# A transformer layer with attention and 32 routed experts: head groups paired, and 24 expert tiles placed into the last batch's routing

## Chip, cores and metric

One core of a Trainium2 chip runs the whole layer in one launch. The metric is the device time in microseconds. The kernel before took 908.1 us (median of three runs, 907.49 to 908.64).

## What is computed

x has 16 batches of 512 tokens with 128 features. Cut to what matters:

```
sa, ca, ga, sb, cb, gb = split(silu(c) @ wmod)          # per batch, ga and gb kept away from 0
h = layernorm(x) * (1 + ca) + sa
q, k = rms_norm per head of h @ Wq.T, h @ Wk.T;  v = h @ Wv.T     # 16 heads of 8
x = x + ga * (softmax(q k^T / sqrt(8)) v) @ Wo.T
h = layernorm(x) * (1 + cb) + sb
e = argmax(h @ gate_w);  s = sigmoid(max(h @ gate_w))   # one of 32 experts per token
routed = (silu(h*s @ G[e]) * (h*s @ U[e])) @ D[e]       # 128 -> 256 -> 128
shared = (silu(h @ sg) * (h @ su)) @ sd
out = x + gb * (shared + routed)
```

## The kernel before

Each engine has its own program, written out by hand; engines meet by semaphores alone. Work on a batch has three letters in the code: a_* prepares it (layer norm, q, k and v, their norms, the fp16 stacks of heads), unmarked functions are its attention, and c_* what follows (output projection, second layer norm, routing, shared experts). In `attend`, which each engine runs once per batch, the attention of batch b is interleaved with a_* of batch b+1 and c_* of batch b-1. PE and ACT count 32 slots in it, one per pair of heads and token tile; lists such as OUT_SLOTS say at which slot a piece stands. DVE and POOL have their pieces in a fixed order.

In a slot PE makes the scores of a pair of heads (L1255, 32 pairs), ACT exponentiates them (L546), and after every second slot `values` (L1266) multiplies four heads' probabilities with vx: per head 8 columns of v and a column of ones, 16 columns in all, into 16 rows of a PSUM bank pv. Four head groups follow each other in a batch. For each, `evacuate` copies the bank to SBUF (ACT, L570), `transpose_o` transposes it back (PE, four transposes, L1274), and `normalise` divides by the sum of the ones (DVE, a reciprocal L798 and a product L800). `a_copy_qkv` puts new values into vx (L720); `c_ffn_act` makes the gelu-like product of the shared experts (L890, L893), and PE transposes the stacks (L764 on DVE, L1216 on PE).

The routing counts each expert's tokens and finds each token's place in a DRAM table, in which every expert has a region; `c_scatter` writes the token rows there. When all 16 batches are routed, PE and DVE make a table of tiles (128 rows of one expert each) out of the counts. A tile is loaded by SP (L409), transposed (L1429), multiplied with gate and up weights (L1443), activated, transposed (L1450), multiplied with the down weights (L1459), multiplied with the gate gb, added to the residual and scattered to the output by POOL (L517). 64 tiles are written out, more run in a loop; 80 run here. The down weights share SBUF with the probabilities and stacks (`arena`), so SP loads them behind the last scores and values:

```
sp.wait_ge(scores_done, NB * PAIRS)
load_down(0, E // 2)
sp.wait_ge(pv_done, NB * QUADS)
load_down(E // 2, E)
```

PE waits for them (down_w_in), the table and the last shared result just ahead of the first tile. All of x is loaded at the start (x_first, x_second, x_rest). SP's queue also holds the loads of the modulation rows: `load_mod_c(b)` in `attend`, which waits until c_* of the batch before is done (c_z, c_rows).

Of the kernel before, what the change touches and what calls it, by code (L numbers as in the profile page):

```python
# [39 lines left out]
QUADS = G * T  # L40
E, I = 32, 256
# [7 lines left out]
TABLE = TILES + R  # L49
ROW = 3 * D + 4  # L50
# [35 lines left out]
def layer(nc, x, Wq, Wk, Wv, Wo, qn_w, kn_w, gate_w, sg_w, su_w, sd_w, rg_w, ru_w, rd_w, c, wmod, out):  # L86
    ctx = ExitStack()
    with ctx:
# [3 lines left out]
        def sem(name):  # L92
# [8 lines left out]
        z = sb("z", [128, NB * T, D])  # L101
        wgu = sb("wgu", [128, E, 2 * I])
        arena = sb("arena", [128, E * IK * D])
        wd = arena[:, :].rearrange("p (e k d) -> p e k d", e=E, k=IK)
        qk_words = 2 * G * N // 2
        qks = [arena[:, p * qk_words:(p + 1) * qk_words].bitcast(F16).rearrange("p (s g n) -> p s g n", s=2, g=G)
               for p in range(2)]
        NP = 4
        probs = [arena[:, 2 * qk_words + i * 2 * N:2 * qk_words + (i + 1) * 2 * N] for i in range(NP)]
        wmod_sb = arena[:, 2 * qk_words:2 * qk_words + 6 * D]  # L110
# [22 lines left out]
        wraw = arena[:, 2 * qk_words + 6 * D:2 * qk_words + 10 * D].rearrange("p (w d) -> p w d", w=4)  # L133
# [30 lines left out]
        stack = sb("stack", [128, 2, T, H, 32], F16)  # L164
        vx = [sb(f"vx{p}", [128, T, H, 16]) for p in range(2)]
        oT = [sb(f"oT{i}", [128, N]) for i in range(2)]
        rec = sb("rec", [128, 2, T, HG])
# [33 lines left out]
        e_start = sb("e_start", [E, 1])  # L201
        begun = sb("begun", [E, TABLE])
# [14 lines left out]
        stack_words = stack[:, :, :, :, :].rearrange("p s t h c -> p (s t h c)").bitcast(F32)  # L217
        mx = [stack_words[:, i * ROW:(i + 1) * ROW] for i in range(R - 3)] + [
            hT[:, 0:ROW], h_a[:, :, :].rearrange("p t d -> p (t d)")[:, 0:ROW],
            vx[0][:, :, :, :].rearrange("p t h c -> p (t h c)")[:, 0:ROW]]  # L220
# [11 lines left out]
        m_y_bank = [ps_a, ps_c]  # L232


        w_in, c_in, x_first, x_second, x_rest, w_rest, exp_w_in, down_w_in = map(
            sem, ("w_in", "c_in", "x_first", "x_second", "x_rest", "w_rest", "exp_w_in", "down_w_in"))
# [19 lines left out]
        c_ffn_ps, c_tanh, c_ffn, c_down, c_z, c_sum, z_mul, z_last = map(  # L256
            sem, ("c_ffn_ps", "c_tanh", "c_ffn", "c_down", "c_z", "c_sum", "z_mul", "z_last"))

        t_const, t_ps, t_step, pad_out = map(sem, ("t_const", "t_ps", "t_step", "pad_out"))
        t_skip, t_skip_ps = map(sem, ("t_skip", "t_skip_ps"))  # L260
        m_in = [sem(f"m_in{i}") for i in range(R)]
# [15 lines left out]
        EVACUATE_SLOTS = (11, 17, 28, 34)  # L277
        OUT_SLOTS = (14, 20, 30, 36)
# [9 lines left out]
        FFN_BANKS = (sc[0][:, 0:N], sc[0][:, N:], sc[1][:, 0:N], sc[1][:, N:])  # L288
        AHEAD = 3
        SURE = TOKENS // 128  # L290
        TABLE_STEPS = 16
# [8 lines left out]

        def row_of(b):
            if b.reg is None:
                return slice(b.add, b.add + 1)
            return bass.ds(b.at(1, 0), 1)

        def heads_of(t, side):

            return qk[:, t, side * D:(side + 1) * D].rearrange("p (h d) -> p h d", d=DH)

# [32 lines left out]
        def _(sp):  # L342
# [27 lines left out]
            sp.dma_start(z[:, 2 * T:, :], x[2:].rearrange("b (t p) d -> p (b t) d", p=128)).then_inc(x_rest, 16)  # L370
# [28 lines left out]

            sp.wait_ge(t_step, TABLE_STEPS)  # L400
            first_rows = [tile_row(Step(r)) for r in range(AHEAD)]
            sp.wait_ge(pad_out, PADS_OUT)
            sp.wait_ge(c_scat, 16 * T * NB)

            def load_tile(t, r, row=None):
                at = tile_row(t) if row is None else row
# [4 lines left out]
            for n in range(SURE):  # L411
                load_tile(Step(n), n % R, first_rows[n] if n < AHEAD else None)
# [8 lines left out]
        def _(pool):  # L421
# [57 lines left out]
            def c_scatter(b):  # L479
                pool.wait_ge(c_place, b.at(4, 4))  # L480
                pool.wait_ge(c_rows, b.at(3, 3))
                if b.add < NB - 1:
                    pool.wait_ge(c_z, b.at(2, 2))
                alone(pool)
                for t in range(T):
                    if b.add == NB - 1:
                        pool.wait_ge(z_last, t + 1)
                        alone(pool)
# [18 lines left out]
            c_rstd_h(b)  # L507
            c_make_rows(b)
            c_scatter(b)


# [9 lines left out]
            for n in range(SURE):  # L521
                scatter_tile(Step(n), n % R)
# [8 lines left out]
        def _(act):  # L531
# [34 lines left out]
            def evacuate(b, g):  # L566

                act.wait_ge(pv_done, b.at(QUADS, (g + 1) * T))
                need(act, o_ps, b.at(G, g - 1))
                nc.scalar.copy(oT[g % 2][:, :], pv[g % 2][:, :]).then_inc(pv_evac, 1)  # L570
# [6 lines left out]
            def c_ffn_tanh(b, j, banks=ONE_BANK):  # L577
                act.wait_ge(c_ffn_ps, b.at(FFN_STEPS, j + 1))
                if banks is FFN_BANKS:
                    act.wait_ge(c_ffn, b.at(C_FFN, max(0, 2 * j - 2)))  # L580
                nc.scalar.activation(ffn_t[:, j % 2, :], banks[j % len(banks)][:, 0:N // 2], ACT.Tanh, scale=0.5)\
                    .then_inc(c_tanh, 1)
# [5 lines left out]
            def attend(b, p, later, first):  # L588
                for s in range(PAIRS):
# [9 lines left out]
                    if not first:  # L599
# [3 lines left out]
                        if s == EVACUATE_SLOTS[G - 1] - PAIRS:  # L603
# [905 lines left out]
```

## Time and profile before

| | |
|---|---|
| median of three runs | 908.1 us |
| the profiled execution | 910.04 us, span 908.2 us |
| mean granted TensorE clock | 0.966 |
| busy: PE, DVE, ACT, POOL | 93%, 69%, 75%, 25% |
| attention of 16 batches | to about 721 us |
| routing of the last batch, table, first tile load | to about 757 us |
| expert tiles | to the end |

All times below are microseconds from the start of the profiled execution's span. PE is TensorE's matmuls, PEld its weight loads, DVE the vector engine, ACT the scalar engine, SP the engine that issues most transfers (SPq its queue). A clock of 1.00 is 2.4 GHz and one of 0.50 is 1.2 GHz. A row `x4` stands for four instructions in sequence; its duration reaches from the first's start to the last's end. Matmuls in sequence overlap, so the distance from one start to the next is what each costs.

### The profile page before, as it was taken

The numbers are of one execution on the slowest core, as the hardware profiler recorded it, in microseconds if no ns is written. First come the engines' busy times: TensorE is split into PE (matmuls) and PEld (weight loads), VectorE is DVE, ScalarE is ACT, GpSimd is POOL, SyncE is SP. The second block draws the span as 40 slices with busy tenths as digits, with TensorE's granted clock in tenths as the row PEclk, the third lists the DMA queues.
The fourth block names the chain that finished last, engine by engine and source line by source line (L and its number), as shares of the span: only waits on it lengthen the run. The fifth ranks groups of instructions, "written<-read, shape, count | busy, mean of one in ns | idle before, by whom it ended". The sixth has DMA issues, their size and how long they took to land.

```text
span 908.2 us, 18704 instructions
## 1 busy us (share of the span) xinstructions
PE 841.7 (93%) x5753; PEld 387.0 (43%) x5754; DVE 630.8 (69%) x2207; ACT 682.6 (75%) x1124; POOL 223.3 (25%) x297
## 2 busy tenths in 40 slices
PE   4599999999999999999999999999999857999994
PEld 2223434343434443434443434434343344666662
DVE  7555959686867777686859595968673464666763
ACT  1398988888898988897979798888889603666652
POOL 2000121212213030303121212121211222565653
PEclk8599999999999999999999999999999967999998
DMA  3996010101001010101010101010100244555551
GB/s 101 327 303 196 2 53 2 54 11 45 30 25 48 9 54 1 54 1 54 1 54 1 54 1 54 1 54 1 48 20 31 92 149 132 155 156 150 158 143 39
DMA packets 42113, 65.05 MB, mean 72 GB/s; under 512 B 5038, under 2 KB 31815, under 8 KB 42000
## 3 DMA queue, kind: packets, MB, share of 16 engines
q1 hardware_dynamic: 35168, 46.32, 18.1%
q0 software_dynamic: 6656, 16.93, 5.2%
q8 instruction: 58, 0.95, 0.4%
q14 instruction: 55, 0.45, 0.2%
q10 hardware_dynamic: 176, 0.40, 0.1%
HBM read 40.11 MB, written 24.56 MB: 71 GB/s over the span
## 4 chain that ended last, share of the span: by engine, by line
PE 76%; DVE 14%; issue 4%; ACT 2%; DMA 1%; SPq 1%; POOL 0%; DVEq 0%; POOLq 0%; ACTq 0%
PE pv L1266 21%; PE sc L1255 13%; PE sc L1443 7%; PE ps_a L1200 5%; DVE stack L764 4%; PE ps_c L1339 3%; PE pv L1274 3%; PE ps_a L1216 3%; PE ps_a L1330 2%; PE ps_a L1331 2%; PE ps_c L1459 2%; PE ps_c L1300 2%; PE ps_a L1459 2%; PE pv L1450 2%; DVE ffn_t L890 2%
## 5 line engine op out<-in xcount | busy, mean ns | idle before, releaser
L546 ACT ACTIVATE arena<-sc 128x1024 f32<-128x1024 f32 x512 | 511.4, 1036 | 95.9 <-PE sc L1255 95.9
L1266 PE MATMUL pv<-arena,vx 128*16 128x512 f32 x2048 | 270.8, 601 | 0.3 <-ACT arena L546 0.2
L1255 PE MATMUL sc<-arena 32*128 32x512 f16 x1024 | 182.5, 387 | 5.4 <-ACT arena L546 3.6
L1255 PEld LDWEIGHTS sc<-arena 32*128 32x128 f16 x1024 | 45.4, 91 | 219.4 <-issue 127.1
L517 POOL DMA_INDIRECT out<-o_tok,m_id x80 | 78.7, 984 | 69.5 <-issue 40.1
L1443 PE MATMUL sc<-wgu,qk_sq 128*128 x160 | 84.2, 609 | 0.3 <-DVE qk L1120 0.3
L489 POOL DMA_INDIRECT expert_rows<-rows,place_i x64 | 64.0, 1000 | 76.5 <-DVE rows L902 51.3
L628 ACT ACTIVATE qk<-sc 128x256 f32<-128x256 f32 x80 | 30.7, 384 | 50.4 <-PE sc L1443 50.4
L1114 DVE SCALAR_TENSOR_TENSOR qk<-qk,sc 128x256 f32<-128x256 f32 x80 | 33.7, 421 | 49.5 <-ACT qk L628 49.4
L718 DVE TENSOR_TENSOR qk<-ps_a,wn_all 128x256 f32<-128x256 f32 x61 | 25.8, 422 | 60.1 <-ACT qk_sq L551 60.1
L473 POOL TENSOR_SCALAR score<-score 128x4 f32<-128x4 f32 x16 | 5.2, 324 | 221.1 <-ACT score L575 221.1
L1266 PEld LDWEIGHTS pv<-arena,vx 128*16 128x16 f32 x2048 | 33.4, 94 | 59.5 <-issue 38.2
L1200 PE MATMUL ps_a<-wT,hT 128*128 128x384 f32 x122 | 56.9, 549 | 0.8 <-DVE hT L713 0.8
L461 POOL TENSOR_SCALAR rstd_c<-mv_c 128x4 f32<-128x4 f32 x16 | 3.8, 236 | 189.0 <-DVE mv_c L825 189.0
L798 DVE RECIPROCAL rec<-pv 128x16 f32<-128x16 f32 x64 | 16.2, 253 | 40.4 <-PE pv L1274 40.4
L1216 PE MATMUL ps_a<-ident_h,stack 128*128 128x128 f16 x368 | 28.6, 221 | 16.8 <-DVE stack L764 10.4
L764 DVE TENSOR_TENSOR stack<-qk,stack 128x128 f16<-128x128 f32 x128 | 39.0, 377 | 3.8 <-ACT stack L558 3.8
L1330 PE MATMUL ps_a<-tT,sg_sb 128*128 128x256 f32 x120 | 41.3, 426 | 0.2
L1450 PEld LDWEIGHTS pv<-ident,qk 128*128 128x128 f32 x160 | 22.4, 141 | 43.0 <-issue 30.9
L1274 PE MATMUL pv<-ident,oT 128*128 128x128 f32 x256 | 39.6, 277 | 0.7 <-ACT oT L570 0.7
L570 ACT COPY oT<-pv 128x512 f32<-128x512 f32 x64 | 38.3, 598 | 1.2 <-PE pv L1266 1.2
L771 DVE COPY arena<-ps_a 128x1024 f16<-128x1024 f16 x46 | 31.5, 684 | 8.3 <-PE ps_a L1216 8.3
(239 smaller groups left out, 1374.7 us busy)
## 6 DMA issues: line engine op xcount, KB each, us to landing
stack<-expert_rows SPq DMA_DIRECT2D x51, 194.0 KB
expert_rows<-tmp_c SPq DMA_DIRECT2D x2, 3104.0 KB, 24.8
mod_c<-mod_rows SPq DMA_DIRECT2D x16, 256.0 KB
wgu<-in_L_ffn_routed_gate_w SPq DMA_DIRECT2D x1, 4096.0 KB, 24.2
wgu<-in_L_ffn_routed_up_w SPq DMA_DIRECT2D x1, 4096.0 KB, 35.4
hT<-expert_rows SPq DMA_DIRECT2D x10, 194.0 KB
h_a<-expert_rows SPq DMA_DIRECT2D x10, 194.0 KB
vx<-expert_rows SPq DMA_DIRECT2D x10, 194.0 KB
```

The lines of the kernel that those rows point to most:

```text
L489: pl.indirect_dma_start(rows_dram, bass.IndirectOffsetOnAxis(place_i[:, t:t + 1].bitcast(U32), 0), rows[:, t, :], None).then_inc(c_scat, 16)
L517: pl.indirect_dma_start(out_rows, bass.IndirectOffsetOnAxis(m_id[r][:, :].bitcast(U32), 0), m_y[r % RY], None, bounds_check=TOKENS - 1, oo ...
L546: nc.scalar.activation(probs[s % NP], sc[s % 2][:, :], ACT.Exp, scale=c_reg).then_inc(exp_done, 1)
L764: last = v.tensor_tensor(stack[:, side, t, :, k * DH:(k + 1) * DH], heads_of(t, side), stack[:, side, t, :, 0:DH], ALU.subtract)
L1200: te.matmul(banks[t % len(banks)][:, 0:3 * D], hT[:, t * 128:(t + 1) * 128], wT[:, 0:3, :].rearrange("p w d -> p (w d)"), start=True, stop ...
L1216: last = te.transpose(ps[:, side, g, :], stack[:, side, t, g * HG:(g + 1) * HG, :] .rearrange("p h c -> p (h c)"), ident_h[:, :])
L1255: last = te.matmul(sc[s % 2][:, n * N:(n + 1) * N], qks[p][q, 1, g, t * 128:(t + 1) * 128], qks[p][q, 0, g, :], start=True, stop=True)
L1266: last = te.matmul(pv[g % 2][32 * j:32 * j + 16, :], vx[p][:, t, g * HG + j, :], probs[(2 * u + j // 2) % NP][:, j % 2 * N:(j % 2 + 1) * N ...
L1274: last = te.transpose(pv[g % 2][:, t * 128:(t + 1) * 128], oT[g % 2][:, t * 128:(t + 1) * 128], ident[:, :])
L1330: te.matmul(ps[:, 0:N // 2], sg_sb[:, k * 128:(k + 1) * 128], tokens, start=True, stop=True)
L1443: te.matmul(sc[r % 2][:, 0:2 * I], m_xT[r % 2][:, :], wgu[:, expert(r), :].rearrange("p o i -> p (o i)"), start=True, stop=True).then_inc( ...
L1450: last = te.transpose(pv[1][:, k * 128:(k + 1) * 128], m_h[r % 2][:, k * 128:(k + 1) * 128], ident[:, :])
```

## The change

Head groups are paired: a bank pv now takes the heads of two groups. vx has 32 columns per head; an even group's head has its values in columns 0 to 7 and its ones in 16, an odd one's in 8 to 15 and 17, and all else is zero. So two groups accumulate into one bank, in different rows, and evacuate, transpose_o and normalise run twice per batch instead of four times. x is no longer kept whole: z is a ring of four batches, and SP loads x of batch b+3 in batch b. The down weights get their own SBUF, shared with the stacks, the even batches' heads and vx.

In the last batch, PE and DVE list 24 full expert tiles from the counts of the first 14 batches (early_*). The tile loop then starts right behind the attention, and the pieces of the last batch's routing stand at numbered tiles in it (O_TILE, V_NORM, S_TANH, ... for PE, DVE, ACT). The table of the other tiles is made at tiles 15 to 20, and SP waits for it and for all scatters ahead of tile 24.

```diff
-        z = sb("z", [128, NB * T, D])
+        z = sb("z", [128, ZB * T, D])
-        EVACUATE_SLOTS = (11, 17, 28, 34)
-        OUT_SLOTS = (14, 20, 30, 36)
+        EVACUATE_SLOTS = (17, 34)
+        OUT_SLOTS = (20, 36)
+        EARLY_TABLE_SLOTS = (1, 5, 10)
+        O_TILE, OT_TILE, PROJECT_TILE, H_TILE, LOGITS_TILE, COUNT_TILE, DOWNS_TILE = 0, 1, 2, 8, 9, 13, 15
+        FFN_TILES = (9, 12, 13, 14)
+        TABLE_TILES = (15, 16, 18, 18)
+        V_NORM, V_OT, V_RESIDUAL, V_CENTER, V_MODULATE, V_ROUTE, V_PLACE, V_SHARED = 1, 1, 3, 5, 7, 10, 13, 16
...
+            def load_x(b):
+                sp.wait_ge(c_z, b.at(2, 2 - 2 * ZB))
+                sp.dma_start(z[:, z_of(b), :], x[b.add].rearrange("(t p) d -> p t d", p=128)).then_inc(x_more, 16)
...
                 load_mod_c(b)
+                if not first and b.add + ZB - 1 < NB:
+                    load_x(b.plus(ZB - 1))
...
-            sp.wait_ge(scores_done, NB * PAIRS)
+            sp.wait_ge(scores_done, (NB - 1) * PAIRS + 1)
+            sp.wait_ge(pv_done, (NB - 1) * QUADS)
+            sp.wait_ge(c_x1, NB - 1)
             load_down(0, E // 2)
-            sp.wait_ge(pv_done, NB * QUADS)
             load_down(E // 2, E)
...
-            sp.wait_ge(t_step, TABLE_STEPS)
             sp.wait_ge(pad_out, PADS_OUT)
-            sp.wait_ge(c_scat, 16 * T * NB)
+            sp.wait_ge(f_step, EARLY_STEPS)
+            sp.wait_ge(c_scat, 16 * T * EARLY_BATCHES)
             for n in range(SURE):
+                if n == EARLY:
+                    sp.wait_ge(t_step, TABLE_STEPS)
+                    sp.wait_ge(c_scat, 16 * T * NB)
+                load_tile(Step(n), n % R)
...
+            v.memset(skipped[:, :], 0.0)
             for p in range(2):
-                v.memset(vx[p][:, :, :, DH:], 0.0).then_inc(dve_const, 1)
+                v.memset(vx[p][:, :, :, :], 0.0).then_inc(dve_const, 1)
...
-                v.tensor_copy(vx[p][:, t, :, 0:DH], ps[:, 2 * D:3 * D].rearrange("p (h d) -> p h d", h=H)).then_inc(a_qkv, 1)
+                for odd in range(2):
+                    last = v.tensor_copy(vx_heads(p, slice(t, t + 1), odd)[:, 0, :, :, odd * DH:(odd + 1) * DH],
+                                         values_in[:, :, odd])
+                last.then_inc(a_qkv, 1)
...
                 if later:
                     a_inverse_rms(nxt)
-                normalise(b, 0)
...
                 if not first:
                     c_ffn_act(prev, 3)
-                normalise(b, 1)
+                normalise(b, 0)
...
-                    last = te.matmul(pv[g % 2][32 * j:32 * j + 16, :], vx[p][:, t, g * HG + j, :],
+                    last = te.matmul(pv[g // 2][32 * j:32 * j + 32, :], vx[p][:, t, g * HG + j, :],
                                      probs[(2 * u + j // 2) % NP][:, j % 2 * N:(j % 2 + 1) * N],
-                                     start=(t == 0), stop=(t == T - 1))
+                                     start=(u % (2 * T) == 0), stop=(u % (2 * T) == 2 * T - 1))
...
+            pe.wait_ge(exp_w_in, 32)
+            pe.wait_ge(down_w_in, 32)
+            pe.wait_ge(f_step, EARLY_STEPS)
+            values(b, 1, QUADS - 1)
             load_expert(Step(0), 0)
+            pe.wait_ge(o_norm, OG * (NB - 1) + 1)
             m_transpose_x(Step(0), 0)
             for n in range(SURE):
+                if n == EARLY - 1:
+                    pe.wait_ge(t_step, TABLE_STEPS)
+                if n == O_TILE:
+                    transpose_o(b, OG - 1)
+                if n == OT_TILE:
+                    c_transpose_o(b)
...
                 tile(Step(n), n % R, first=n < R)
```

SP's queue at the end of the attention, before (arena holds the down weights):

```order
L359 DMA mod_a<-mod_rows 128x256 [waits a_h]
L366 DMA mod_c<-mod_rows 128x512 [waits c_z,c_rows] x3
L389 DMA arena<-in_L_ffn_routed_down_w 128x32x128 [waits scores_done]
L389 DMA arena<-in_L_ffn_routed_down_w 128x32x128 [waits pv_done]
L398 TENSOR_LOAD t_row_i [waits t_step]
```

and now:

```order
L390 DMA mod_a<-mod_rows 128x256 [waits a_h]
L397 DMA mod_c<-mod_rows 128x512 [waits c_z,c_rows] x3
L426 DMA down_words<-in_L_ffn_routed_down_w 128x32x128 [waits c_x1,pv_done,scores_done]
L426 DMA down_words<-in_L_ffn_routed_down_w 128x32x128
L436 TENSOR_LOAD t_row_i [waits c_scat,f_step,pad_out]
L436 ISA x2
L446 ISA
L446 DMA more_rows<-expert_rows 128x388
```

The waits of the down load itself are earlier ones, its place behind the three mod_c loads (the last for batch 15) is the same, and tile loads follow at once.

PE at the end of the attention, before:

```order
L1255 MATMUL sc1<-arena 128x512 [waits exp_done]
L1255 MATMUL sc1<-arena 128x512
L1266 MATMUL pv1<-arena,vx1 16x512 [waits exp_done]
L1266 MATMUL pv1<-arena,vx1 16x512 x3
L1266 MATMUL pv1<-arena,vx1 16x512 [waits exp_done]
...
L1435 TENSOR_LOAD t_exp_i [waits t_step,z_last,down_w_in,exp_w_in]
L1429 MATMUL pv0<-ident,stack 128x128 [waits m_in0]
```

and now:

```order
L1370 MATMUL pv1<-arena,vx_odd 32x512 [waits exp_done]
L1370 MATMUL pv1<-arena,vx_odd 32x512 x3
L1370 MATMUL pv1<-arena,vx_odd 32x512 [waits f_step,exp_done,down_w_in,exp_w_in]
L1370 MATMUL pv1<-arena,vx_odd 32x512 x3
L1546 TENSOR_LOAD t_exp_i
L1540 MATMUL pv0<-ident,more_rows 128x128 [waits m_in0,o_norm]
L1378 MATMUL pv1<-ident,oT1 128x128 [waits pv_evac]
L1378 MATMUL pv1<-ident,oT1 128x128 x3
L1540 MATMUL pv0<-ident,more_rows 128x128 [waits m_xT_sb,m_in1]
```

The wait for the down weights stood behind the whole routing; it stands ahead of the last values now, and the first tile's transpose comes ahead of the last output transposes.

DVE in the middle of a batch, around its normalise pieces, before:

```order
L743 SCALAR_TENSOR_TENSOR rs<-rs_tmp,rs 128x128 [waits a_rs]
L798 RECIPROCAL rec<-pv 128x16 [waits o_ps]
L800 TENSOR_TENSOR o_tok<-pv,rec 128x4x32 [waits o_rec]
L749 TENSOR_TENSOR qk<-qk,rs 128x1024 [waits a_rs]
...
L893 SCALAR_TENSOR_TENSOR ffn_h<-ffn_t,ps_a 128x256 [waits c_ffn]
L798 RECIPROCAL rec<-pv 128x16 [waits o_ps]
L800 TENSOR_TENSOR o_tok<-pv,rec 128x4x32 [waits o_rec]
L771 COPY arena<-ps_a 128x8x128 [waits a_stT]
```

and now:

```order
L784 SCALAR_TENSOR_TENSOR rs<-rs_tmp,rs 128x128 [waits a_rs]
L790 TENSOR_TENSOR qk<-qk,rs 128x1024 [waits a_rs]
...
L938 SCALAR_TENSOR_TENSOR ffn_h<-ffn_t,ps_a 128x256 [waits c_ffn]
L839 RECIPROCAL rec<-pv 128x32 [waits o_ps]
L843 TENSOR_TENSOR o_tok<-pv,rec 128x4x32 [waits o_rec]
L843 TENSOR_TENSOR o_tok<-pv,rec 128x4x32
L812 COPY qks_odd<-ps_a 128x8x128 [waits a_stT]
```

The first normalise has gone from between the norms of q and k, and what is left stands behind the last gelu product.

## Rows read from the trace of the kernel before

**Rows 1.** The page: engines' busy time, and the chain's shares by engine.
```profile
PE 841.7 (93%) x5753; PEld 387.0 (43%) x5754; DVE 630.8 (69%) x2207; ACT 682.6 (75%) x1124; POOL 223.3 (25%) x297
PE 76%; DVE 14%; issue 4%; ACT 2%; DMA 1%; SPq 1%; POOL 0%; DVEq 0%; POOLq 0%; ACTq 0%
```

**Rows 2.** Windows: busy us by engine, instructions, granted clock, DMA share, GB/s; the attention.
```profile
95.00:750.00 655.00, 633.65 (x4598) 270.57 (x4597) 476.12 (x1677) 542.38 (x727) 133.84 (x182) 0.99 0.11 35
```

**Rows 3.** The chain, in order of time: start, us, what; one piece per batch.
```profile
149.11 2.55 DVE stack L764 x8
...
625.03 2.54 DVE stack L764 x8
```

**Rows 4.** Timeline of PE in a batch; in brackets the idle time before and its releaser.
```profile
672.00 0.61 PE L1216 MATMUL ps_a<-ident_h,stack 128*128 128x128 f16 x8 [0.41 <-DVE ffn_h L893]
```

**Rows 5.** Windows (columns PE, PEld, DVE, ACT, POOL): last batch's routing, and the first tiles.
```profile
720.00:756.00 36.00, 18.41 (x86) 13.88 (x86) 19.22 (x80) 2.81 (x7) 10.31 (x13) 0.69 0.55 169
757.00:761.00 4.00, 3.55 (x7) 1.66 (x7) 0.74 (x2) 1.25 (x5) 0.00 (x0) 0.50 0.72 188
```

**Rows 6.** The chain in the tiles: PE's pieces of one tile.
```profile
771.43 0.11 PE pv L1429
771.54 0.86 PE sc L1443 x2
772.40 0.22 PE pv L1450 x2
772.62 0.45 PE ps_c L1459 x4
```

**Rows 7.** Windows: the tiles.
```profile
771.00:860.00 89.00, 88.77 (x484) 59.73 (x484) 62.12 (x216) 56.18 (x216) 52.76 (x54) 1.00 0.56 154
```

**Rows 8.** Timeline of DVE at the start.
```profile
1.51 0.48 DVE L668 MEMSET vx<- 128x512 f32 x1
...
7.27 0.17 DVE L938 SCALAR_TENSOR_TENSOR wn<-qw,kw 128x8 f32<-128x8 f32 x1 [0.57 <-DMA kw<-in_L_attn_kn_w]
```

**Rows 9.** Timeline of PE at slot 30 of a batch.
```profile
679.22 0.61 PE L1274 MATMUL pv<-ident,oT 128*128 128x128 f32 x4
679.76 0.39 PE L1255 MATMUL sc<-arena 32*128 32x512 f16 x2
```

**Rows 10.** Timeline of DVE: the first normalise of a batch and what follows it.
```profile
659.59 0.25 DVE L798 RECIPROCAL rec<-pv 128x16 f32<-128x16 f32 x1
...
660.08 1.22 DVE L749 TENSOR_TENSOR qk<-qk,rs 128x1024 f32<-128x1024 f32 x1
```

**Rows 11.** Groups by line and shape: busy us, mean ns; idle before and releaser.
```profile
L1266 PEld LDWEIGHTS pv<-arena,vx 128*16 128x16 f32 x2048 | 33.4, 94 | 59.5 <-issue 38.2 <-ACT arena L546 21.3
L1274 PEld LDWEIGHTS pv<-ident,oT 128*128 128x128 f32 x256 | 29.2, 141 | 11.8 <-issue 6.6 <-ACT oT L570 1.9
L1216 PEld LDWEIGHTS ps_a<-ident_h,stack 128*128 128x128 f16 x368 | 22.4, 98 | 34.6 <-issue 23.4 <-DVE stack L764 11.0
L1330 PEld LDWEIGHTS ps_a<-tT,sg_sb 128*128 128x128 f32 x120 | 18.0, 190 | 8.0 <-DVE ffn_h L893 8.0
L720 DVE COPY vx<-ps_a 128x128 f32<-128x128 f32 x61 | 17.1, 281 | 0.0
```

**Rows 12.** The chain near the end of the attention: eight values matmuls.
```profile
716.57 0.98 PE pv L1266 x8
```

**Rows 13.** Timeline of SP's queue at the end of the attention (a duration includes its waits).
```profile
634.80 83.29 SPq L366 DMA_DIRECT2D mod_c<-mod_rows  x3
718.87 7.86 SPq L389 DMA_DIRECT2D arena<-in_L_ffn_routed_down_w  x2
```

**Rows 14.** The down weights' two transfers, from the issue to the landing.
```profile
DMA to landing us min/median/max: 13.1/15.3/17.5
```

**Rows 15.** Windows: after the down weights.
```profile
736.00:738.00 2.00, 2.00 (x7) 1.55 (x6) 1.79 (x15) 0.48 (x2) 0.01 (x1) 0.50 0.29 91
```

**Rows 16.** Timeline of PE: gate_up of tile 24.
```profile
797.80 1.02 PE L1443 MATMUL sc<-wgu,qk_sq 128*128 x2
```

More of the change, by code:

```diff
@@ L995, in attend @@
                 if not first:
-                    normalise(prev, G - 1)
+                    normalise(prev, OG - 1)
+                if b.add == NB - 1:
+                    early_tiles()
                 if later:
@@ L1005, in attend @@
                     c_residual(prev)
+                if b.add == NB - 1:
+                    early_rows()
                 if later:
@@ L1143, in _ @@
             for n in range(SURE):
+                if n == V_NORM:
+                    normalise(b, OG - 1)
+                if n == V_OT:
+                    c_copy_oT(b)
+                if n == V_RESIDUAL:
+                    c_residual(b)
+                if n == V_CENTER:
+                    c_center(b)
+                if n == V_MODULATE:
+                    c_modulate(b)
+                if n == V_ROUTE:
+                    c_route(b)
+                if n == V_PLACE:
+                    c_find_place(b)
+                for j in range(FFN_STEPS):
+                    if n == V_FFN[j]:
+                        c_ffn_act(b, j)
+                if n == V_SHARED:
+                    c_shared(b)
+                if n == V_TABLE[0]:
+                    t_experts()
+                if n == V_TABLE[1]:
+                    t_tiles()
+                if n == V_TABLE[2]:
+                    t_rows()
+                if n == V_TABLE[3]:
+                    t_repeated()
                 tile(Step(n), n % R, first=n < R)
@@ L1341, in c_downs, with early_count, early_sum, early_places @@
                 last.then_inc(c_down, 1)
+            def early_count():
+                te.matmul(ps_a[0:E, 0:1], counts[:, :], ones_b[:, 0:1], start=True, stop=True).then_inc(f_ps, 1)
+            def early_sum():
+                pe.wait_ge(f_step, 3)
+                te.matmul(ps_a[0:E, 0:1], upto[:, :], e_tiles[:, :], start=True, stop=True).then_inc(f_ps, 1)
+            def early_places():
+                pe.wait_ge(f_step, 12)
+                te.matmul(ps_a[0:1, 0:EARLY], ones_f[0:E, :], at_row[:, 0:EARLY], start=True, stop=True)
+                te.matmul(ps_a[0:1, 128:128 + EARLY], expert_id[:, :], own[:, 0:EARLY], start=True, stop=True).then_inc(f_ps, 1)
             b = Step(0)
@@ L1393, in _ @@
             b = Step(NB - 1)
-            values(b, 1, QUADS - 1)
-            transpose_o(b, G - 1)
-            c_transpose_o(b)
-            c_project(b)
-            c_transpose_h(b)
-            for t in range(T):
-                c_logit(b, t)
-            for j in range(FFN_STEPS - 1):
-                c_ffn_step(b, j, None, FFN_BANKS)
-            c_count(b)
-            c_ffn_step(b, FFN_STEPS - 1, None, FFN_BANKS)
-            pe.wait_ge(c_place, 4 * NB)
-            te.matmul(pv[0][0:E, 0:1], counts[:, :], ones_b[:, 0:1], start=True, stop=True).then_inc(t_ps, 1)
@@ L1408, in _ @@
-            for t in range(T):
-                c_downs(b, t, FFN_BANKS)
-            pe.wait_ge(t_step, 4)
-            te.matmul(pv[0][0:E, 0:1], upto[:, :], e_tiles[:, :], start=True, stop=True)
-            te.matmul(pv[0][0:1, 128:129], e_tiles[:, :], ones_f[0:E, :], start=True, stop=True).then_inc(t_ps, 1)
-            pe.wait_ge(t_step, 13)
-            te.matmul(pv[1][0:1, 0:TABLE], ones_f[0:E, :], at_row[:, :], start=True, stop=True)
-            te.matmul(pv[1][0:1, 128:128 + TABLE], expert_id[:, :], own[:, :], start=True, stop=True).then_inc(t_ps, 1)
@@ L1448, in m_transpose_h @@
                 need(pe, m_hT_sb, t.at(1, 0))
+                if t.reg is None and t.add == 0:
+                    pe.wait_ge(o_norm, OG * NB)
                 for k in range(IK):
```

388 lines of the change are left out of this document (234 added, 154 removed).

## The prediction

> **What bounds the kernel now.** I read the page first: its busy shares say which engine is scarce, its chain which engine sets the end. PE is busy 93% of the span and makes 76% of the chain; DVE follows with 14% [rows 1]. Then the windows, because a share of the whole span mixes stages. In the attention, from 95 to 750 us, PE is busy 633.65 of 655 us, DVE 476 and ACT 542 [rows 2]: PE paces that stage, and ACT, for all its work, waits for it. The chain repeats there. Its stack piece of DVE stands at 149.11 and, eleven batches later, at 625.03 [rows 3], so a batch takes 43.27 us. That this piece is in the chain at all says that DVE holds PE up once per batch: PE idles 0.41 us for a gelu product ahead of a stack transpose [rows 4]. So a batch has two stretches, one in which a shorter DVE program helps, up to that wait, and one behind it in which a shorter PE program does.
>
> After the attention the last batch is routed alone. From 720 to 756 PE is busy 18.41 us, at a mean granted clock of 0.69, and DVE 19.22 [rows 5]; a chain of dependent small steps, not an engine, sets the pace. The down weights (4 MB) are loaded in that stretch, and nobody waits for them. Then expert tiles follow one another, 0.11 + 0.86 + 0.22 + 0.45 = 1.64 us each on PE [rows 6], with PE busy 88.77 of 89 us and DVE 62.12 [rows 7]. The change touches all of these stages and the start.
>
> **Start: +2.6 us.** DVE opens the program with memsets, 0.48 us for 512 columns [rows 8], and goes on to the layer norm without a pause. The two for vx grow to 2048 columns: at 0.48/512 per column 1.9 us each, together +2.9. One of 104 columns for skipped and two more of the ones add about 0.3. Against that, DVE waited 0.57 us for the key weights [rows 8], and coming later it won't. Bounds 2.0 and 3.3. The smaller first load of x is put at nothing: the first batches wait for their own x by a semaphore of its own, and the weight loads behind it are needed 600 us later.
>
> **Attention: -13.7 us.** Per batch two of four output transposes of PE go, two of four evacuations of ACT (which has room) and two of four reciprocals of DVE.
> - In PE's stretch the four transposes of slot 30 stand from 679.22 to the next scores at 679.76 [rows 9]: 0.54 us saved.
> - In DVE's stretch the transposes of slot 14 go too, but PE then waits for DVE all the longer. What counts is DVE's program: normalise of the first group leaves the stretch (659.59 to 660.08, 0.49 us [rows 10]) and stands behind the gelu product that releases PE. The value copies, 0.28 us [rows 11], are split in two halves each; I take a fixed part of 0.06 for two of them that lie on this path (none at best, 0.25 for both at worst). Net 0.37.
> - So 0.91 per batch: 12.7 for fourteen batches, and about 1.0 for batch 0, which has no batch before it and so no DVE stretch. The last one is put at zero: it saves about a us on PE, but gets four small matmuls and some sixteen small DVE operations for the early table.
>
> Bounds: 0.54 per batch and nothing from DVE (8.6 in all); the gap at slot 14 in full as well, some 1.2 per batch (17.8).
>
> The values matmuls write 32 rows instead of 16 from the same 512 columns, so I keep their time, 0.98 us for eight [rows 12]. Their weight loads double in width; the matmul before hides them, and the price without that cover is rival 3. The loads of x per batch cost nothing: each stands on SP behind a mod load that waits for the same event, and its data are needed a batch later.
>
> **The end of the attention: a new wait for the down weights.** The load of these weights now needs only the first scores of the last batch, so it reads as if it began 40 us sooner. But SP is in order, and its order shows the load behind the last mod_c load, which waits until DVE has written the rows of batch 14, near the end of the last batch. SP stood at three such loads from 634.80 and came to the down weights at 718.87 [rows 13]. So the load leaves at nearly the same place in the attention as before. Its first part landed 17.5 us after its issue [rows 14], and between 736 and 738 the DMA engines were still 29% busy [rows 15]: the end is about 736.6. Since SP no longer waits for the last scores and values, I take 736.0. What is new is who waits. PE now stands at the down weights **ahead of the last values**, where before it did the routing meanwhile. So PE idles some 17 us, from about 718.5 (its values of 716.57 [rows 12] and the last scores) to 736, both less what was gained before, and everything that it did in that time comes behind it.
>
> One rule bears on this place. Nothing in these rows shows whether the first tile loads, which SP issues right behind the 4 MB, land before or after them; the sum takes them as landed when PE has done the last values. The Trainium skill (DMA: Bandwidth & Descriptors, section Queues, rings and completion order) says that within one queue of one DMA engine descriptors start in order, so by it no tile load overtakes the weights. The sum would then be longer by about a us, an estimate from that rule; it is inside the stalls below.
>
> **Tail: -4.1 us.** I count from the landing to the gate_up of tile 24, which started at 797.80 [rows 16].
> - Last values 1.0 [rows 12]. Routing at full clock: 18.41 x 0.69 = 12.7 [rows 5], less the values, 11.7.
> - The tiles' pieces ahead of that gate_up: 24 of 0.86, 26 of 0.11, 23 of 0.22, 21 of 0.45 [rows 6]: 38.0.
> - Half clock: after its idle time up to 756 PE had 0.50 from 757 to 761 and worked 3.55 us there [rows 5]; behind 17 us of waiting I take a loss of 3, between 2 and 6.
> - Stalls where DVE, POOL or ACT deliver a piece late: DVE has 19.22 us of routing [rows 5] and, at 62.12 us in 54 tiles [rows 7], 1.15 per tile, 27.6 for 24: 47 in all, which fits into 57. But tile 24 also waits for the last table, the scatters and a load behind them. I take 4, between 0 and 11.
>
> Together 57.7, so it stands at 736.0 + 57.7 = 793.7 before the shift by what came earlier: 4.1 sooner. The routing's waits are filled with tiles, but the wait for the weights comes in. What follows tile 24, 110.4 us, is unchanged.
>
> **Sum.** 2.6 - 13.7 - 4.1 = -15.2. The profiled execution took 910.04, which gives 894.8 on its scale. It stood 1.9 above the median of 908.1, so the forecast is **892.9**.
>
> **Rivals.**
> 1. Pairing gives little: DVE and ACT set the pace once PE is relieved, and 0.35 per batch is left, 5 us. For it: DVE is in the chain of each batch [rows 3, 4]. Against it: PE is busy 97% of that stage [rows 2]. 2.6 - 5 - 4.1: 901.6.
> 2. The interleave stalls: routing pieces queue behind tiles' pieces on DVE, ACT and POOL, and tile 24 comes 66 us after the landing instead of 57.7. The tail then loses 4.2: 901.2.
> 3. **Slower.** The wider weight loads of the values come out from under the matmuls. 16 columns took 94 ns, f32 loads of 128 columns 141 and 190 [rows 11]: 7 to 14 ns for 16 columns more, times 2048, 14 to 28 us. It turns the sign from 15.2/2048 = 7.4 ns exposed each; at 14 the time is 921. Against it: an f16 load of 128 columns took 98 ns [rows 11], hardly more than one of 16. The Trainium skill (TensorE: Matmul & The Clock Gate, section LDWEIGHTS (loading the stationary operand)) gives a load its columns over 1.2 in ns, so 13 ns more here and 27 us in all if nothing hides it, an estimate by that rule; by it the first load would take 13 ns, and the row has 94.
> 4. The change does what its waits say: the load comes early, PE's 17 us and the half clock go, and some 19 us more are won, 874. SP's order speaks against it.
>
> **How the numbers follow.** The forecast (888 to 898) has 0.60, rivals 1 and 2 0.14 each, rivals 3 and 4 0.06 each. The range takes in the bounds of the forecast's own terms as far as they don't all fall on one side, and both cases near 901: 884 to 902. The runs of before agree within 0.13%, so 0.2% (1.8 us) is what can be told from no change. Faster by over that 0.92 (all but rival 3 and a heap of bad ends), within it 0.02, slower 0.06.
>
> **What would show it.** Start: the first scores 2.6 us later. Attention: the stack piece every 42.35 us; no transposes at slot 30; output transposes x128. End: one PE idle time of 14 to 18 us with the down weights' DMA as releaser, ahead of the last values, and the 1.2 GHz level behind it. Tail: gate_up of tile 24 some 57 us after that wait, 1.64 per tile from there. It is wrong if the batch period stays above 42.9 or eight values take over 1.0 us (rivals 1, 3), if PE waits under 5 us for the weights (rival 4), or if tile 24 comes over 64 us after them (rival 2).

## The result, and the profile after

The changed kernel took 900.07 us (median of 11 runs, 898.65 to 904.38) where the kernel before took 906.92 (median of 11 runs, 904.83 to 909.46): a ratio of 0.9929, 95% interval 0.9910 to 0.9948, so some 6.4 us faster. The forecast was 15.2 us. The profiled executions took 900.65 and 910.04; the readings below are made between these two.

The page of the changed kernel: engines' busy time, and the chain by engine.

```profile
PE 820.2 (91%) x5632; PEld 376.6 (42%) x5633; DVE 633.4 (70%) x2252; ACT 667.7 (74%) x1092; POOL 223.4 (25%) x297
PE 74%; DVE 14%; issue 5%; ACT 3%; DMA 3%; SPq 0%; POOL 0%; DVEq 0%; POOLq 0%; ACTq 0%
```

PE is busy 21.5 us less, with some 120 fewer instructions, but the span fell by only 9.3. A DMA share of 3% is new in the chain [rows 1].

The chain of the changed kernel, in order of time (start, us, what): the stack piece of two batches that are eleven apart, and then the end of the attention.

```profile
149.56 2.54 DVE down_words L805 x8
...
620.52 2.54 DVE down_words L805 x8
...
708.21 2.00 PE ps_c L1440 x16
...
710.96 0.70 DVE rows L947
...
711.73 0.32 SPq L397
...
713.58 18.12 DMA down_words<-in_L_ffn_routed_down_w
```

A batch takes 470.96/11 = 42.81 us instead of 43.27 [rows 3]: 0.45 less, half of the 0.91 of the forecast. Such a mean includes one or two batches that take 0.1 to 0.4 us longer than the rest; the usual batch takes 43.22 before and 42.78 now, and the expectations below start from 42.78. Runs with the same attention agree on it within 0.01. Then the chain goes as forecast: DVE writes the rows of batch 14 (to 711.66), SP issues the last mod_c load (L397), only then the down weights, and PE does the last values when they have landed.

The timeline of PE in the changed kernel: the first scores; a batch's slot 30; slot 14 and the first stack transposes of the next batch; the wait for the weights; tile 24.

```profile
35.44 0.40 PE L1359 MATMUL sc<-down_words 32*128 32x512 f16 x4 [0.88 <-DVE down_words L812]
...
588.00 0.62 PE L1320 MATMUL ps_c<-ident_h,down_words 128*128 128x128 f16 x8
588.56 0.39 PE L1359 MATMUL sc<-down_words 32*128 32x512 f16 x2
...
607.75 0.39 PE L1359 MATMUL sc<-qks_odd 32*128 32x512 f16 x2 [0.50 <-ACT arena L584]
...
624.00 0.61 PE L1320 MATMUL ps_a<-ident_h,down_words 128*128 128x128 f16 x8 [0.39 <-DVE ffn_h L938]
...
731.79 1.94 PE L1370 MATMUL pv<-arena,vx_odd 128*32 128x512 f32 x8 [18.77 <-DMA down_words<-in_L_ffn_routed_down_w]
...
790.81 1.02 PE L1556 MATMUL sc<-wgu,qk_sq 128*128 x2
```

The wait at slot 14 is new: where the transposes were, PE now stands 0.50 us for ACT's exponentials. The wait for DVE at the stack transposes is as long as before (0.39 against 0.41 [rows 4]). DVE, which before had no idle time of more than 0.11 us from the residual (L817) to the stack piece, now has some, as its timeline shows:

```profile
611.83 0.29 DVE L784 SCALAR_TENSOR_TENSOR rs<-rs_tmp,rs 128x128 f32<-128x128 f32 x1
612.16 1.22 DVE L790 TENSOR_TENSOR qk<-qk,rs 128x1024 f32<-128x1024 f32 x1
...
619.72 0.42 DVE L935 SCALAR_TENSOR_TENSOR ffn_t<-ffn_t,ps_a 128x256 f32<-128x256 f32 x1 [0.18 <-ACT ffn_t L617]
```

It waits 0.18 us for a tanh of ACT, which starts at 619.31, just behind the end of PE's matmul for it (618.68 + 0.59). So from slot 36 (594.72) to the stack transposes (624.00) a batch takes 29.28 us, 0.09 less than before, and from there to the next slot 36 it takes 13.51, 0.35 less.

### The profile page after: what moved, and what is told of

Same layout as the page of the kernel before. It is cut to its first block, busy times and chain, and to the rows that moved or that the text cites. A ratio compares the mean times of both kernels' runs of the same rounds, so it can differ in the third digit from the quotient of the medians.

```text
span 898.9 us, 18420 instructions
## 1 busy us (share of the span) xinstructions
PE 820.2 (91%) x5632; PEld 376.6 (42%) x5633; DVE 633.4 (70%) x2252; ACT 667.7 (74%) x1092; POOL 223.4 (25%) x297
## 3 DMA queue, kind: packets, MB, share of 16 engines
q1 hardware_dynamic: 40736, 46.32, 18.7%
## 4 chain that ended last, share of the span: by engine, by line
PE 74%; DVE 14%; issue 5%; ACT 3%; DMA 3%; SPq 0%; POOL 0%; DVEq 0%; POOLq 0%; ACTq 0%
PE pv L1370 21%; PE sc L1359 13%; PE sc L1556 7%; PE ps_a L1304 5%; DVE down_words L805 4%; PE ps_c L1440 4%; PE sc L1572 3%; PE ps_a L1431 3%; PE ps_a L1320 3%; PE ps_a L1432 2%; ACT arena L584 2%; DMA down_words<-in_L_ffn_routed_down_w 2%; PE ps_c L1404 2%; PE pv L1565 2%; PE pv L1378 2%
## 5 line engine op out<-in xcount | busy, mean ns | idle before, releaser
L1370 PE MATMUL pv<-arena,vx_odd 128*32 128x512 f32 x1024 | 137.2, 608 | 18.8 <-DMA down_words<-in_L_ffn_routed_down_w 18.8
L1370 PE MATMUL pv<-arena,down_words 128*32 128x512 f32 x1024 | 137.2, 608 | 0.0
L1359 PE MATMUL sc<-down_words 32*128 32x512 f16 x512 | 91.7, 386 | 7.6 <-ACT arena L584 6.4
L1359 PE MATMUL sc<-qks_odd 32*128 32x512 f16 x512 | 90.4, 384 | 4.3 <-ACT arena L584 4.2
L1359 PEld LDWEIGHTS sc<-down_words 32*128 32x128 f16 x512 | 22.8, 91 | 115.0 <-issue 59.2
L1359 PEld LDWEIGHTS sc<-qks_odd 32*128 32x128 f16 x512 | 22.7, 90 | 106.2 <-issue 55.6
L1572 PE MATMUL sc<-down_words,qk_sq 128*128 x320 | 49.1, 276 | 0.2 <-ACT qk_sq L672 0.2
L1320 PE MATMUL ps_a<-ident_h,down_words 128*128 128x128 f16 x368 | 28.6, 221 | 17.3 <-DVE down_words L805 11.3
L1572 PEld LDWEIGHTS sc<-down_words,qk_sq 128*128 128x128 f32 x320 | 42.1, 191 | 0.4 <-issue 0.3
L805 DVE TENSOR_TENSOR down_words<-qk,down_words 128x128 f16<-128x128 f32 x128 | 39.0, 376 | 4.1 <-ACT down_words L596 4.1
```

Of the source, the lines that this page charges most:

```text
L805: last = v.tensor_tensor(stack[:, side, t, :, k * DH:(k + 1) * DH], heads_of(t, side), stack[:, side, t, :, 0:DH], ALU.subtract)
L1320: last = te.transpose(ps[:, side, g, :], stack[:, side, t, g * HG:(g + 1) * HG, :] .rearrange("p h c -> p (h c)"), ident_h[:, :])
L1359: last = te.matmul(sc[s % 2][:, n * N:(n + 1) * N], qks[p][q, 1, g, t * 128:(t + 1) * 128], qks[p][q, 0, g, :], start=True, stop=True)
L1370: last = te.matmul(pv[g // 2][32 * j:32 * j + 32, :], vx[p][:, t, g * HG + j, :], probs[(2 * u + j // 2) % NP][:, j % 2 * N:(j % 2 + 1) * ...
L1572: last = te.matmul(m_y_bank[r % 2], m_hT[r % 2][:, k * 128:(k + 1) * 128], wd[:, expert(r), k, :].rearrange("p o d -> p (o d)"), start=(k ...
```

## Experiments

**The down load first.** In the last batch SP issues the down weights ahead of the last mod_c load:

```diff
 def attend(b, p, later, first):
...
+    if b.add == NB - 1:
+        sp.wait_ge(scores_done, (NB - 1) * PAIRS + 1)
+        sp.wait_ge(pv_done, (NB - 1) * QUADS)
+        sp.wait_ge(c_x1, NB - 1)
+        load_down(0, E // 2)
+        load_down(E // 2, E)
     load_mod_c(b)
```

> The changed kernel with one move on SP's queue: in the last batch the two loads of the down weights, with their three waits, are issued ahead of the last mod_c load instead of behind it. Theory: the changed kernel lost 18.8 us of PE, ahead of the last values matmuls, only because SP stood at the mod_c load until DVE had written the rows of batch 14 (711.66). Then the load leaves some 30 us earlier, PE has no wait for the down weights, the clock stays at 2.4 GHz, and the time falls by 15 to 21 us against the changed kernel, to 879 to 885 where that takes 900. Rival A: the routing's chain on DVE and POOL sets the pace of the first 24 tiles, and the 18.8 us come back as waits inside them: PE's wait goes but gate_up of tile 24 comes more than 75 us behind the last scores, gain under 8 us. Rival B: the load was slow for another reason and its landing moves by less than 10 us: PE still waits over 8 us.

Measured: 884.64 us, ratio 0.9749 to the kernel before (0.9717 to 0.9780), 15.4 us under the changed kernel's 900.07. The timeline of SP's queue, then that of PE, then a window (PE, PEld, DVE, ACT, POOL, clock, DMA share, GB/s):

```profile
686.72 6.34 SPq L414 DMA_DIRECT2D down_words<-in_L_ffn_routed_down_w  x2
711.49 0.33 SPq L397 DMA_DIRECT2D mod_c<-mod_rows  x1
```

```profile
716.26 0.44 PE L1540 MATMUL pv<-ident,more_rows 128*128 128x128 f32 x1 [1.47 <-DMA more_rows<-expert_rows]
...
718.65 0.47 PE L1540 MATMUL pv<-ident,more_rows 128*128 128x128 f32 x1 [1.09 <-DMA more_rows<-expert_rows]
718.92 2.01 PE L1556 MATMUL sc<-wgu,qk_sq 128*128 x2
...
774.73 1.02 PE L1556 MATMUL sc<-wgu,qk_sq 128*128 x2
```

```profile
716.00:720.00 4.00, 2.65 (x8) 1.74 (x9) 0.84 (x3) 0.53 (x2) 0.96 (x1) 0.53 0.96 309
```

The load leaves 25 us earlier, PE's 18.8 us are gone, and gate_up of tile 24 comes 16.1 us sooner. SP's order was the cause, and the interleave does not give the time back elsewhere. What is left are two short waits for the first tiles, whose loads still stand behind mod_c, and, against what I expected, 1.2 GHz behind them (a granted clock of 0.53).

**PE's wait moved instead.** SP as in the change, but PE waits for the down weights only where it multiplies with them:

```diff
-            pe.wait_ge(down_w_in, 32)
...
             def m_downs(t, r):
+                if t.reg is None and t.add == 0:
+                    pe.wait_ge(down_w_in, 32)
```

> The changed kernel with PE's wait for the down weights moved from ahead of the last values matmuls to ahead of the first down matmul of a tile; SP's order is unchanged, so the load lands as late as before (731.8). Theory: what PE did between 731.8 and the first down matmul at 742.4 can come earlier, if the first tile's rows are there. Where transfers of one queue go in order, the first tile lands only behind the down weights, and PE does no more than the last values (2 us) and then stands at the first tile's transpose: gain 2 to 5 us against the changed kernel. Rival: the tile loads pass the weights; then PE stands at the first down matmul instead, and 8 to 10 us are won.

Measured: 900.93 us (ratio 0.9925, 0.9899 to 0.9950), no gain over the change. PE's timeline:

```profile
715.67 1.06 PE L1370 MATMUL pv<-arena,vx_odd 128*32 128x512 f32 x8 [0.94 <-ACT arena L584]
734.61 0.45 PE L1540 MATMUL pv<-ident,more_rows 128*128 128x128 f32 x1 [17.88 <-DMA more_rows<-expert_rows]
```

The last values come at once, and PE then stands 17.88 us for the rows of tile 0, a transfer of 194 KB. The rival, that tile loads pass the weights, is out; the wait only changed its name. The 2 to 5 us that I expected did not come: the second half of the weights, issued at 715.3, landed 18.7 us later, at 734.0, and the rows of tile 0 only behind it, at 734.5.

**Transposes put back.** From here to the added memset each version ran once (894.42 to 908.34 us), and only its batch period is read. Four transposes that nothing uses, once at slot 14, once at slot 30:

```diff
+                    if s == 14:
+                        need(pe, o_norm, b.at(OG, 0))
+                        for t in range(T):
+                            te.transpose(pv[1][:, t * 128:(t + 1) * 128], ident[:, :], ident[:, :])
```

> The changed kernel with four transposes of the identity put back at slot 14 of each batch, into the other bank, where the unpaired kernel had its first output transposes; nothing uses them. Theory: without them PE waits 0.50 us for ACT's exponentials at this slot, so taking them out gave next to nothing; with them the batch period rises by at most 0.15 us from 42.78, and PE's wait for ACT at this slot goes. Rival: the loss against the forecast lies in the values matmuls with 32 columns or in the split copies, and slot 14 is PE's own time: the period rises by 0.45 to 0.6.

> The same at slot 30: four transposes of the identity into the bank that has been read. Theory: this slot is PE's own time and carried nearly all that pairing gave; the period rises by 0.40 to 0.55 us from 42.78, back to 43.2 or 43.3, that of the kernel before. Rival: the gain came from DVE or from fewer evacuations on ACT; the period rises by less than 0.2.

The chain with the pad at slot 14, and then with that at slot 30:

```profile
151.46 2.54 DVE down_words L805 x8
...
622.59 2.54 DVE down_words L805 x8
```

```profile
150.53 2.54 DVE down_words L805 x8
...
625.95 2.54 DVE down_words L805 x8
```

Over eleven batches 42.83 and 43.22 us: the transposes of slot 14 cost 0.02, those of slot 30 cost 0.41. The waits of PE from 95 to 705 us (total, times, longest), in the changed kernel and with the pad at slot 14:

```profile
PE sc L1359 <- ACT arena L584: 7.2, 15, 0.5
```

```profile
PE sc L1359 <- ACT arena L584: 0.7, 2, 0.5
```

What is put back at slot 14 takes the place of the wait for ACT.

**Narrow values.** The values matmuls with 16 of their 32 columns:

```diff
-                    last = te.matmul(pv[g // 2][32 * j:32 * j + 32, :], vx[p][:, t, g * HG + j, :],
+                    last = te.matmul(pv[g // 2][32 * j:32 * j + 16, :], vx[p][:, t, g * HG + j, 0:16],
```

> The changed kernel with the values matmuls cut to the first 16 of their 32 columns, so 16 rows of the bank (the sums of the ones are left out, and the reciprocals are replaced by a constant of the same shape; the routing then differs, so only the attention's batch period is read). Theory: eight values matmuls took 0.985 us before and 0.997 now, 1.5 ns more for each weight load, and only the stretch from the stack transposes to slot 36 is paced by PE throughout; the period falls from 42.78 by 0.05 to 0.20 us. Rival (the slower case of the forecast, in a milder form): the wider loads took most of the 0.46 us per batch that are missing; the period falls by 0.35 us or more.

The chain:

```profile
149.07 2.54 DVE down_words L805 x8
...
618.34 2.55 DVE down_words L805 x8
```

42.66 us per batch, 0.15 less than 42.81. The width is not free: 16 calls per batch make 0.15/16 = 9 ns per call of eight matmuls, about 1.2 ns for each matmul with its weight load. The edit narrows the load and the rows that the matmul writes together, so which of them costs this is not shown. The load's own row in the changed kernel is

```profile
L1370 PEld LDWEIGHTS pv<-arena,vx_odd 128*32 128x32 f32 x1024 | 20.2, 108 | 48.4 <-issue 38.7 <-ACT arena L584 9.7
```

so a load takes 108 ns instead of 94 [rows 11], 14 more, while PE's pace shows 1.2: most of it lies beside the matmuls.

**ACT relieved, and one copy.** The exponentials of slots 11 to 13 halved; the values copied in one instruction; both.

```diff
+                n = N if s in (11, 12, 13) else 2 * N
-                nc.scalar.activation(probs[s % NP], sc[s % 2][:, :], ACT.Exp, scale=c_reg).then_inc(exp_done, 1)
+                nc.scalar.activation(probs[s % NP][:, 0:n], sc[s % 2][:, 0:n], ACT.Exp, scale=c_reg).then_inc(exp_done, 1)
```

```diff
-                for odd in range(2):
-                    last = v.tensor_copy(vx_heads(p, slice(t, t + 1), odd)[:, 0, :, :, odd * DH:(odd + 1) * DH],
-                                         values_in[:, :, odd])
-                last.then_inc(a_qkv, 1)
+                v.tensor_copy(vx[p][:, t, :, 0:DH], ps[:, 2 * D:3 * D].rearrange("p (h d) -> p h d", h=H)).then_inc(a_qkv, 1)
```

> The changed kernel with the exponentials of slots 11, 12 and 13 cut to the first of two heads (the other's old ones are used again; the routing differs a little). Theory: at these slots PE has nothing beside scores and values, and ACT's exponentials, 0.94 us each against some 0.82 of PE's work, set the pace; with them shorter PE's wait of 0.50 us at slot 14 goes, the shared experts' matmuls and their tanh come earlier, and DVE's wait of 0.18 us for that tanh goes too; but DVE's own program then holds PE at the stack transposes, so the period falls by 0.10 to 0.25 us and PE's wait for DVE there grows to 0.6 to 0.9. Rival: ACT is the bound of the whole stretch and DVE only seems to be; the period falls by 0.45 or more and the wait for DVE does not grow.

> The changed kernel with each token tile's values copied by one DVE instruction again, as before the change (an odd group's heads then have their values in the even columns, so the placing of the values is left out and the routing differs; only the batch period is read). Theory: each split added 0.06 us, and two of four lie on DVE's path to the stack transposes; the period falls by 0.03 to 0.13 us from 42.78. Rival: the split copies stand where DVE waits for ACT and cost nothing; no change beyond 0.02.

> Both edits at once: the exponentials of slots 11 to 13 halved and the values copied by one instruction again (the placing of the values and half of three slots' exponentials are left out; only the batch period is read). Alone, the first took the period from 42.78 to 42.61 and the second left it at 42.78. Theory: there are two limits of nearly one length in this stretch, PE behind ACT (slot 14, then the tanh for which DVE waits 0.18 us) and DVE's own program; with ACT relieved DVE's program is the limit, and the copies now count: the period falls by 0.05 to 0.13 below 42.61, and PE still waits for DVE. Rival: DVE's program is not a limit there at all and the 0.17 came from ACT alone; the period stays within 0.02 of 42.61.

The chains: ACT relieved, one copy, both.

```profile
148.30 2.54 DVE down_words L806 x8
...
617.75 2.54 DVE down_words L806 x8
```

```profile
148.91 2.54 DVE down_words L802 x8
...
619.73 2.54 DVE down_words L802 x8
```

```profile
147.16 2.54 DVE down_words L803 x8
...
615.81 2.54 DVE down_words L803 x8
```

42.68, 42.80 and 42.60 us per batch (42.62, 42.78 and 42.55 in the usual one). Relieving ACT gives 0.14; one copy alone gives nothing, against what I expected; behind the relieved ACT the same copy gives 0.07. So two limits of nearly one length run beside each other in this stretch: PE behind ACT, up to the tanh that DVE waits for, and DVE's own program. Shortening either alone shows the other. The chain of the page says so too: with ACT relieved it runs through DVE's program in every batch, and DVE's share is 33% instead of 14%:

```profile
PE 51%; DVE 33%; issue 8%; DMA 3%; ACT 3%; POOL 0%; SPq 0%; DVEq 0%; ACTq 0%; POOLq 0%
```

The chain of the kernel before already told this. DVE's product behind the inverse root (L749), which follows the removed normalise, stands on it in three of 14 batches only:

```profile
270.70 1.13 DVE qk L749
...
357.17 1.13 DVE qk L749
...
660.16 1.13 DVE qk L749
```

In a usual batch it comes to DVE's last steps from PE, through the tanh:

```profile
623.36 0.45 PE ps_a L1331 x2
...
623.82 0.39 ACT ffn_t L581
...
624.24 0.43 DVE ffn_t L890
```

So a shorter DVE program alone could give little here; PE's way to the tanh had to get shorter as well, and there PE now stands 0.50 us for ACT. With ACT relieved, PE has a wait for DVE that it had not before, as its waits from 95 to 705 show; my expectation that the wait at the stack transposes would grow was wrong:

```profile
PE ps_a L1321 <- DVE ffn_h L939: 5.4, 14, 0.4
PE ps_c L1399 <- DVE h_c L887: 4.1, 13, 0.6
```

**One more DVE piece.** A memset of 32 columns where the first normalise had been:

```diff
+                    v.memset(spare[:, b.add, :], 0.0)
                     a_normed(nxt)
```

> The changed kernel with one more small DVE instruction per batch, a memset of 32 columns that nothing reads, between the last step of the inverse root and the product that needs it, where the kernel before had a normalise. Theory: DVE waits there for its own result, 0.33 us from start to start against 0.21 between independent instructions, so a normalise at this place cost about 0.12 less than its length and its removal gave as much less; the small one is free, and the period stays within 0.03 us of 42.78. Rival: DVE's pieces simply add up; the period rises by 0.06 to 0.12.

```profile
611.40 0.29 DVE L785 SCALAR_TENSOR_TENSOR rs<-rs_tmp,rs 128x128 f32<-128x128 f32 x1
611.65 0.09 DVE L1099 MEMSET spare<- 128x32 f32 x1
611.73 1.22 DVE L791 TENSOR_TENSOR qk<-qk,rs 128x1024 f32<-128x1024 f32 x1
```

The period is 42.81, unchanged, but that proves little, since DVE waits 0.18 us for the tanh behind it anyway. The timeline of DVE decides: from the last step to the product it is 0.33 us with the memset between them, as without it. DVE had stood there for its own result, on which the product waits (a_rs).

**Tile loads first, and a shorter start.** On top of the first experiment, the loads of tiles 0 to 7 ahead of the last mod_c load; and then also the odd batches' vx cleared behind the preparation of batch 0:

```diff
                     load_down(E // 2, E)
+                    sp.wait_ge(pad_out, PADS_OUT)
+                    sp.wait_ge(f_step, EARLY_STEPS)
+                    sp.wait_ge(c_scat, 16 * T * EARLY_BATCHES)
+                    for n in range(R):
+                        load_tile(Step(n), n)
                 load_mod_c(b)
```

> The version with the down load ahead of the last mod_c load, and now the loads of the first eight tiles ahead of it as well. Theory: PE no longer waits for tiles 0 and 1 (1.47 and 1.09 us at 716 to 719) and does not fall to 1.2 GHz there, so 3 to 6 us are won against that version (884.6), 879 to 882. Rival: the last batch's output transposes wait for ACT and the projections for DVE in any case, the first tiles only wait elsewhere; less than 1.5 us.

> The version before this one, with the clearing of the odd batches' vx (2048 columns and its ones) moved on DVE from the start to behind the preparation of batch 0. Theory: the start lost 2.6 us to two large memsets on DVE's path and later gave back about 1.7 of it while the transfers of the start still set the pace (first stack piece +2.57 against before, fifth 0.45 a batch as in the rest); the first scores come 2 us earlier, and 0.3 to 1.2 us of it are left at the end. Rival: all 2 us are left at the end.

Measured: 881.10 us (879.15 to 881.95; ratio 0.9705, 0.9671 to 0.9739) and 880.88 (878.93 to 881.66; 0.9705, 0.9671 to 0.9740). The tile loads give 3.5 us. In PE's timeline the first tile's transpose follows the last values without a wait, and its gate_up takes 1.02 us, at a granted clock of 1.00 from 716 to 720, where it took 2.01 in the first experiment:

```profile
715.71 1.06 PE L1371 MATMUL pv<-arena,vx_odd 128*32 128x512 f32 x8 [0.94 <-ACT arena L585]
716.71 0.33 PE L1541 MATMUL pv<-ident,more_rows 128*128 128x128 f32 x1
717.47 0.65 PE L1379 MATMUL pv<-ident,oT 128*128 128x128 f32 x4 [0.44 <-ACT oT L609]
...
718.07 1.02 PE L1557 MATMUL sc<-wgu,qk_sq 128*128 x2
```

The shorter start brought the first scores from 36.28 to 33.17, yet only 0.2 us lie between the two medians, less than either's spread, so neither my 0.3 to 1.2 nor its rival, all 2 us, is borne out. Both versions are 19 us under the changed kernel and 25 under the one before.

## Why the prediction was wrong, point by point

- **Start, +2.6.** Right at its place: first scores at 35.44 against 32.87. At the first stack piece (106.78 against 105.89) only 0.89 of it was left. Kernels with the same code up to there came to that piece between 106.6 and 108.6, so how much of the start reaches the end is not settled. A start 3.1 us shorter, in the last experiment, left 0.7 there.
- **Attention, -13.7: the step that failed.** "So 0.91 per batch" was 0.45. Slot 30, put at 0.54 of PE's time, is worth 0.41 by the pad at that slot: 0.10 of the 0.54 comes back, as the next scores start 0.56 behind the stack transposes now (588.00 to 588.56), where the output transposes had started 0.46 behind them (678.76 to 679.22). The DVE stretch, put at 0.37, gave 0.09, and "What counts is DVE's program" is the mistake in it. On the chain of the kernel before that program stands in three of 14 batches only, and rows 4 and 10 were read in one of them; in the rest PE and the tanh lead. DVE's own way to the product behind the inverse root got shorter by 0.27 (17.71 to 17.44 us from slot 36; the removed normalise filled a gap of 0.12 that stays), but PE, with nothing at slot 14 beside scores and values, ran into ACT, and the tanh came only 0.09 earlier (24.59 us behind slot 36 instead of 24.68). "PE then waits for DVE all the longer" named the wrong engine. And "so I keep their time" for the values was off by 0.15 per batch. It was rival 1 in effect: its mechanism, DVE and ACT setting the pace once PE is relieved, holds between slot 14 and the stack transposes. That its 901.6 lies so close to the result is partly luck, as it had 0.35 per batch for 0.45 and the tail came out differently.
- **Rival 3, the wide loads.** Its mechanism exists at about a tenth of its price: 1.2 ns per load instead of 7 to 14, some 2 us in all. The rows have 14 ns more for each load (108 against 94). By the rule of the Trainium skill (TensorE: Matmul & The Clock Gate, section LDWEIGHTS (loading the stationary operand)), columns over 1.2 in ns, 16 more columns take 13 ns more, an estimate with which this difference agrees. The 94 ns themselves are far from the 13 that it gives for 16 columns, and there the rows decide.
- **The new wait.** Right: 18.77 us at the last values, where 17 were forecast, and SP's order is the cause, shown by the first experiment. The weights landed at 731.7; 736.0 less the 6.0 by which the attention ended earlier (L1440 at 708.21, where its counterpart stood at 714.26) is 730.0.
- **The tile loads behind the weights.** In the second experiment the rows of tile 0 were there 0.5 us after the weights and 17.88 after PE. The Trainium skill (DMA: Bandwidth & Descriptors, section Queues, rings and completion order) says that each DMA engine takes the descriptors of a ring in order and that a semaphore's increment lands behind that engine's earlier writes; the trace agrees. In the changed kernel itself this cost nothing: PE went from the last values to the transpose of tile 0 (733.66) without a wait.
- **Tail, -4.1.** From the landing to tile 24 it took 59.1 us (57.7 forecast). Tile 24 stands 7.0 sooner than before (790.81 against 797.80 [rows 16]), and 6.0 of these came from the attention: the interleave as built gave 1 us, and 16 more when the weights came in time. Behind tile 24 the span went on for 108.1 us instead of 110.4, for which no experiment has a cause. That is 2.3 us for which the forecast had nothing.
- **The sum.** Tile 24 was forecast at 793.7 - 11.1 = 782.6 and came 8.2 later: 5.1 because the start and the attention together gave 6.0 instead of 11.1, 1.7 because the weights landed later behind it, 1.4 in the tail. With the 2.3 behind tile 24 the spans differ by 9.3. The medians differ by 6.9 and the ratio says 6.4, as the profiled execution of before lies 3.1 above the median of all its runs and that of the change only 0.6. The signs that the prediction named for its failure did not catch it: a period of 42.81 lies under its 42.9, which was set 0.55 above the forecast's 42.35, eight values took 1.00 us from start to start, PE waited 18.77 for the weights, and tile 24 came 59.1 behind them.

## What to carry to other kernels

Work taken from an engine's program at one place is worth the distance to the next limit at that place: compare what every engine does per slot there (here an exponential of 0.94 us on ACT against some 0.82 of scores and values), not the engines' shares of the stage. Follow the chain through several repeats before naming the engine that leads a stretch, as one batch can be an exception. A condition made weaker does nothing while the instruction stands in a queue behind one with a stronger condition; read the order of the queue, and look for who waits for the transfer in its new place. And an earlier load helps its follower only if that one isn't queued behind something else.

## What had not been expected of the hardware

- A weight load of 32 f32 columns takes 108 ns instead of the 94 of 16, and by the narrowed version a matmul with its load costs only 1.2 ns more for it.
- SP's issue of a 194 KB tile load behind the 4 MB of weights took up to 7.4 us in the changed kernel, where 0.34 is usual.
- DVE took 0.33 us from the start of one 128-column step to the next that needs its result, 0.21 where the next did not (616.14 to 616.35 in the kernel before); a memset of 0.09 between them was free.
